# A graph layer on one core: the last node group of message passing split in two, and the aggregate cleared by GpSimd

### What is the reference?

```python
def _gru_cell(m, h, wih, whh, bih, bhh):
    i_r, i_z, i_n = jnp.split(m @ wih.T + bih, 3, axis=-1)
    h_r, h_z, h_n = jnp.split(h @ whh.T + bhh, 3, axis=-1)
    r = jax.nn.sigmoid(i_r + h_r)
    z = jax.nn.sigmoid(i_z + h_z)
    n = jnp.tanh(i_n + r * h_n)
    return (1.0 - z) * n + z * h

def _gated_graph_conv(x, src, dst, emask, W, wih, whh, bih, bhh):
    h = x
    for i in range(STEPS):                       # 3
        msg = (h @ W[i])[src] * emask[:, None]
        agg = jax.ops.segment_sum(msg, dst, num_segments=N)
        h = _gru_cell(agg, h, wih, whh, bih, bhh)
    return h

for t in range(T):                               # 3 edge types
    h_msg = h_msg + _gated_graph_conv(h, src, dst, (edge_type == t), conv_w[t], ...)
x = layernorm(h + h_msg) * gamma + beta
return jnp.where(x >= 0, x, 0.1 * x)
```

### Which lines change?

`SIZES` gets two groups of 112 nodes where one of 224 was, so a step has 9 groups and 54 units instead of 8 and 48, and the last step stores 15 pieces of output instead of 14; a group of 112 is one tile of rows, so the operations that worked on two tiles take `tiles_in(g, b)`. The clears of `agg` ahead of steps two and three move from ScalarE, where they stood between the units of the last group, to GpSimd, behind its last gather of the step and with the same waits. The parity of the state buffer that holds the second type's weights, and of the counts of stored rows, follows the odd number of groups. The plan's numbers of batches come out the same up to the last wide group but for a few slots in it, both reach 181 of 195 batches at the end of that group, and the remaining 14 come among the units of the first group of 112.

```diff
-SIZES = (2 * PT,) + (GW,) * (GROUPS - 1) + (2 * PT,)
+SIZES = (2 * PT,) + (GW,) * (GROUPS - 1) + (PT, PT)
...
 def halves(n):
+    g = n // TYPES % NG if n < TYPES * NG * (STEPS - 1) else n - TYPES * NG * (STEPS - 1)
+    return -(-SIZES[g] // (2 * PT))
+
+def tiles_in(g, b):
+    return min(2, SIZES[g] // PT - 2 * b)
...
+        def rows_stored(s, i):
+            return 16 * ((TYPES * NG * s + 1 - i) // 2)
...
-        def raw(t):
-            flat = (hn, hT[1], hn)[t][:, :, :, :].rearrange("p t k n -> p (t k n)")
+        def raw(s, t):
+            flat = (hn, hT[(s * NG + 1) % 2], hn)[t][:, :, :, :].rearrange("p t k n -> p (t k n)")
...
-            for c in range(2):
+            for c in range(tiles_in(g, b)):
                 for k in range(KC):
                     mm = e.transpose(ptr[:, c, k * P:(k + 1) * P], src[:, k, (2 * b + c) * PT:(2 * b + c + 1) * PT], ident[:, :])
...
-        def act_clear(e, s, g):
-            if s:
-                e.wait_ge(S["added"], s * MB)
-                e.wait_ge(V[s - 1]["done"], 1)
-                e.wait_ge(S["pz"], (s - 1) * UNITS + (g + 1) * NU)
+        def pool_clear(e, s, g):
+            e.wait_ge(S["added"], s * MB)
+            e.wait_ge(V[s - 1]["done"], 1)
+            e.wait_ge(S["pz"], (s - 1) * UNITS + (g + 1) * NU)
+            a, n = node_at(g), width(g) + (DT if g == 0 else 0)
+            e.memset(agg[:, :, a:a + n], 0.0).then_inc(S["cleared"], 1)
+
+        def act_clear(e, g):
             a, n = node_at(g), width(g) + (DT if g == 0 else 0)
             e.activation(agg[:, :, a:a + n], zero[:, 0:1].unsqueeze(2).to_broadcast([P, KC * TYPES, n]), ACT.Copy).then_inc(S["cleared"], 1)
...
-            e.activation(rows[:, 2 * b:2 * b + 2, 0:C], ptr[:, :, :], ACT.Copy).then_inc(S["rows_hi"], 1)
+            w = tiles_in(g, b)
+            e.activation(rows[:, 2 * b:2 * b + w, 0:C], ptr[:, 0:w, :], ACT.Copy).then_inc(S["rows_hi"], 1)
...
             @block.gpsimd
...
+                    if not last(s):
+                        for g in range(NG):
+                            pool_clear(e, s + 1, g)
...
             @block.scalar
...
-                        if not last(s) and UNITS - NU <= v < UNITS - 1:
-                            act_clear(e, s + 1, v - (UNITS - NU))
...
-                    if not last(s):
-                        for g in range(NU - 1, NG):
-                            act_clear(e, s + 1, g)
```

More of the change, by code:

```diff
@@ L980, in halves @@
 def halves(n):
-    if n < TYPES * NG * (STEPS - 1):
-        return SIZES[n // TYPES % NG] // (2 * PT)
-    return SIZES[n - TYPES * NG * (STEPS - 1)] // (2 * PT)
+    g = n // TYPES % NG if n < TYPES * NG * (STEPS - 1) else n - TYPES * NG * (STEPS - 1)
+    return -(-SIZES[g] // (2 * PT))
+def tiles_in(g, b):
+    return min(2, SIZES[g] // PT - 2 * b)
 def halves_before(n):
@@ L1089, in gnn @@
         pre_landed = [nc.alloc_semaphore(f"g{s}_pre_landed") for s in range(STEPS)]
-        ROWS = TYPES * NG // 2
         ROW_HALVES = halves_before(TYPES * NG * (STEPS - 1))
@@ L1097, in stored_before @@
         def stored_before(o):
-            return sum(32 if node_at(g) + 2 * (b + 1) * PT <= N else 48 for i, (g, b, u) in enumerate(ENDS[:o]) if i % 2 == o % 2)
+            return sum(32 if node_at(g) + (2 * b + tiles_in(g, b)) * PT <= N else 48 for i, (g, b, u) in enumerate(ENDS[:o]) if i % 2 == o % 2)
+        def rows_stored(s, i):
+            return 16 * ((TYPES * NG * s + 1 - i) // 2)
         def width(g):
@@ L1156, in pe_products @@
         def pe_products(e, s, t):
-            wi, wm = raw(t)
+            wi, wm = raw(s, t)
             e.wait_ge(w_type[t], 32 * (s + 1))
@@ L1331, in dve_lo @@
             e.wait_ge(S["rows_hi"], halves_before(n) + b + 1)
-            e.tensor_tensor(rows[:, 2 * b:2 * b + 2, C:2 * C], ptr[:, :, :], rows[:, 2 * b:2 * b + 2, 0:C], ALU.subtract).then_inc(S["rows_lo"], 1)
+            w = tiles_in(g, b)
+            e.tensor_tensor(rows[:, 2 * b:2 * b + w, C:2 * C], ptr[:, 0:w, :], rows[:, 2 * b:2 * b + w, 0:C], ALU.subtract).then_inc(S["rows_lo"], 1)
         def visit(v):
@@ L1346, in act_spreads @@
                 e.wait_ge(S["moments"], moments_at(o, k))
-                e.activation(spread[k][:, :], inverse[k][:, :], ACT.Sqrt).then_inc(S["spread"], 1)
+                w = tiles_in(*ENDS[o][:2])
+                e.activation(spread[k][:, 0:w], inverse[k][:, 0:w], ACT.Sqrt).then_inc(S["spread"], 1)
         def dve_moments(e, v, step):
             for o, k in visit(v):
-                g, b, _ = ENDS[o]
+                w = tiles_in(*ENDS[o][:2])
                 z = levels[:, 2 * (o % 2):2 * (o % 2) + 2, :]
@@ L1356, in dve_moments @@
                     e.wait_ge(S["outer"], o + 1)
-                for c in range(2):
+                for c in range(w):
                     step(e.bn_stats(stat[:, c, :], ptr[:, c, :] if k == 0 else z[:, c, :]))
-                for c in range(2):
+                for c in range(w):
                     step(e.bn_aggr(mean[k][:, c, :], stat[:, c, :]))
-                e.tensor_scalar(inverse[k][:, :], mean[k][:, :, 1], 1e-5, None, ALU.add).then_inc(S["moments"], 1)
+                e.tensor_scalar(inverse[k][:, 0:w], mean[k][:, 0:w, 1], 1e-5, None, ALU.add).then_inc(S["moments"], 1)
         def dve_level(e, v, step):
             for o, k in visit(v - 1):
+                w = tiles_in(*ENDS[o][:2])
                 z = levels[:, 2 * (o % 2):2 * (o % 2) + 2, :]
@@ L1367, in dve_level @@
                 e.wait_ge(S["spread"], moments_at(o, k))
-                step(e.reciprocal(inverse[k][:, :], spread[k][:, :]))
+                step(e.reciprocal(inverse[k][:, 0:w], spread[k][:, 0:w]))
                 if k == 0 and o >= 2:
                     e.wait_ge(out_store[o % 2], stored_before(o))
-                for c in range(2):
+                for c in range(w):
                     if k == 0:
@@ L1379, in dve_scale @@
             for o, (g, b, u) in enumerate(ENDS):
-                z = levels[:, 2 * (o % 2):2 * (o % 2) + 2, :]
+                w = tiles_in(g, b)
+                z = levels[:, 2 * (o % 2):2 * (o % 2) + w, :]
                 if u + 2 == v:
@@ L1383, in dve_scale @@
                     e.wait_ge(S["scales"], 32)
-                    step(e.tensor_tensor(z, z, scales[:, 0:1, :].to_broadcast([PT, 2, C]), ALU.mult))
-                    step(e.tensor_tensor(z, z, scales[:, 1:2, :].to_broadcast([PT, 2, C]), ALU.add))
+                    step(e.tensor_tensor(z, z, scales[:, 0:1, :].to_broadcast([PT, w, C]), ALU.mult))
+                    step(e.tensor_tensor(z, z, scales[:, 1:2, :].to_broadcast([PT, w, C]), ALU.add))
                 if u + 3 == v:
@@ L1388, in dve_scale @@
                     e.wait_ge(parked_in[o % 2], 16 * (o // 2 + 1))
-                    e.tensor_tensor(z, z, parked[:, 2 * (o % 2):2 * (o % 2) + 2, :], ALU.add).then_inc(S["outer"], 1)
+                    e.tensor_tensor(z, z, parked[:, 2 * (o % 2):2 * (o % 2) + w, :], ALU.add).then_inc(S["outer"], 1)
         def dve_reset_gate(e, s, v):
@@ L1451, in _ @@
                         for i in range(2):
-                            e.wait_ge(row_store[i], 16 * ROWS * s)
+                            e.wait_ge(row_store[i], rows_stored(s, i))
                     with e.Fori(0, rounds) as r:
@@ L1534, in _ @@
                     for o, (g, b, u) in enumerate(ENDS):
-                        a = node_at(g) + 2 * b * PT
+                        a, w = node_at(g) + 2 * b * PT, tiles_in(g, b)
                         if u == v:
@@ L1538, in _ @@
                                 e.wait_ge(out_store[o % 2], stored_before(o))
-                            e.dma_start(parked[:, 2 * (o % 2):2 * (o % 2) + 2, :], acc_rows[a:a + 2 * PT, :].rearrange("(a p) c -> p a c", p=PT)).then_inc(parked_in[o % 2], 16)
+                            e.dma_start(parked[:, 2 * (o % 2):2 * (o % 2) + w, :], acc_rows[a:a + w * PT, :].rearrange("(a p) c -> p a c", p=PT)).then_inc(parked_in[o % 2], 16)
                         if u + 5 == v:
                             e.wait_ge(S["outer"], o + 1)
-                            if a + 2 * PT <= N:
-                                e.dma_start(out[a:a + 2 * PT, :].rearrange("(a p) c -> p a c", p=PT), levels[:, 2 * (o % 2):2 * (o % 2) + 2, :]).then_inc(out_store[o % 2], 16)
+                            if a + w * PT <= N:
+                                e.dma_start(out[a:a + w * PT, :].rearrange("(a p) c -> p a c", p=PT), levels[:, 2 * (o % 2):2 * (o % 2) + w, :]).then_inc(out_store[o % 2], 16)
                             else:
@@ L1547, in _ @@
                             e.wait_ge(S["final"], o + 1)
-                            e.dma_start(xf[a:a + 2 * PT, :].rearrange("(a p) c -> p a c", p=PT), parked[:, 2 * (o % 2):2 * (o % 2) + 2, :]).then_inc(out_store[o % 2], 16)
+                            e.dma_start(xf[a:a + w * PT, :].rearrange("(a p) c -> p a c", p=PT), parked[:, 2 * (o % 2):2 * (o % 2) + w, :]).then_inc(out_store[o % 2], 16)
```

(4 more changed lines are left out.)

### Where does the old version spend its time?

One profiled execution on the slowest core, in us unless ns is written; L12 is line 12 of the kernel. 1 busy time (PEld: TensorE's weight loads), 2 busy tenths in 40 slices (PEclk: granted clock), 3 DMA queues, 4 the chain that ended last, 5 costly groups with the idle time before them and its releaser, 6 DMA issues. The chain is left out here.

```text
span 2980.5 us, 42072 instructions
## 1 busy us (share of the span) xinstructions
PE 2576.9 (86%) x13717; PEld 1678.8 (56%) x13717; DVE 1551.9 (52%) x3109; ACT 702.9 (24%) x1454; POOL 1369.1 (46%) x1412
## 2 busy tenths in 40 slices
PE   4898899778999988579999987689999886699998
PEld 3433555365555546355555546555555456599998
DVE  6798777445455545145555553356777664411111
ACT  2312000111111113211211114112222213264443
POOL 0000500056666663556666662566666640144443
PEclk8899899889999999789999998799999996799999
DMA  4400766334444443434444443334444435023332
GB/s 122 144 1 1 256 241 244 117 106 128 145 142 138 139 133 100 147 100 131 142 146 142 145 124 119 114 115 119 132 131 133 117 86 146 13 63 91 92 64 31
DMA packets 200470, 357.64 MB, mean 120 GB/s; under 512 B 28280, under 2 KB 155395, under 8 KB 200166
## 3 DMA queue, kind: packets, MB, share of 16 engines
q0 software_dynamic: 66864, 167.97, 20.8%
q1 hardware_dynamic: 129474, 183.27, 19.0%
q10 hardware_dynamic: 3956, 4.19, 0.6%
HBM read 289.25 MB, written 66.61 MB: 119 GB/s over the span
## 5 line engine op out<-in xcount | busy, mean ns | idle before, releaser
L1465 POOL DMA_INDIRECT xnT<-h_rows,idx x780 | 786.2, 1008 | 391.2 <-issue 203.7
L1138 PEld LDWEIGHTS g_pagg<-g_onehot,xnT 128*128 128x128 f16 x4680 | 313.2, 98 | 382.9 <-issue 372.9
L1138 PE MATMUL g_pagg<-g_onehot,xnT 128*128 128x126 f16 x4680 | 383.1, 220 | 152.2 <-issue 149.6
L1465 POOL DMA_INDIRECT xnT<-xn_rows,idx x366 | 366.5, 1001 | 202.2 <-issue 94.4
L1309 DVE TENSOR_TENSOR g_agg<-g_agg,g_pagg 128x252 f32 x585 | 243.5, 416 | 316.2 <-PE g_pagg L1138 109.6
L1312 DVE SCALAR_TENSOR_TENSOR g_onehot<-iota_keys,shift,keys 128x252 f16<-128x252 f16 x585 | 268.0, 474 | 0.7 <-issue 0.6
L1215 PE MATMUL g_pr<-g_agg,g_wc 128*128 128x448 f32 (+1 forms) x576 | 232.8, 526 | 24.4 <-DVE g_agg L1309 14.2
L1215 PE MATMUL g_pr<-g_hT,g_wh 128*128 128x448 f32 (+1 forms) x576 | 228.2, 516 | 27.0 <-issue 19.4
L1263 ACT ACTIVATE g_nT<-g_t,g_bi 128x448 f32<-128x448 f32 (+1 forms) x144 | 89.5, 622 | 646.3 <-DVE g_t L1406 387.0
L1215 PE MATMUL g_pi<-g_agg,g_wc 128*128 128x448 f32 (+1 forms) x576 | 231.0, 523 | 9.3 <-issue 6.8
L1215 PE MATMUL g_ph<-g_hT,g_wh 128*128 128x448 f32 (+1 forms) x576 | 230.0, 521 | 6.7 <-issue 6.1
(11 more groups left out here) (358 smaller groups left out, 3389.2 us busy)
## 6 DMA issues: line engine op xcount, KB each, us to landing
ma_R<-q_cols SPq DMA_DIRECT2D x27, 896.0 KB, 10.0
f_w<-in_L_ffn_W SPq DMA_DIRECT2D x16, 1024.0 KB, 7.6
h_cols<-g_hn SPq DMA_DIRECT2D x36, 448.0 KB
h_rows<-g_rows SPq DMA_DIRECT2D x36, 448.0 KB
g_hT<-h_cols SPq DMA_DIRECT2D x36, 448.0 KB
mix_R<-q_cols SPq DMA_DIRECT2D x15, 896.0 KB, 8.2
xnT<-h_rows,idx POOLq DMA_INDIRECT x780
ma_R<-q_cols SPq DMA_DIRECT2D x9, 1120.0 KB, 6.0
```

The lines of the kernel that those rows point to most:

```text
L1138: mm = e.matmul(pg[:, k * TYPES:(k + 1) * TYPES, :].rearrange("p t d -> p (t d)"), rows[:, c, o:o + P], hot[:, c, :], start=(c == 0 and pa ...
L1465: e.indirect_dma_start(ring[:, b % SLABS, c, :], None, tables[s], bass.IndirectOffsetOnAxis(ap=idx[:, o:o + 1], axis=0)).then_inc(landed[b ...
```

### How fast was the old version?

| what | value |
|---|---|
| time, median of 3 runs | 2978.89 us (2971.23 to 2979.9) |
| the profiled execution: own time, span | 2982.2 us, 2980.5 us |
| TensorE busy | 2576.9 us, 86% of the span |
| VectorE busy | 1551.9 us, 52% |
| ScalarE busy | 702.9 us, 24% |
| GpSimd busy | 1369.1 us, 46% |
| clears of the aggregate on ScalarE (L1250) | 20, median 2432 ns |
| all engines at the end of step one, 1150 to 1167 us | TensorE 11.20, VectorE 10.41, ScalarE 0.00, GpSimd 5.33 us busy of 17 |
| stretch 2444 to 2500 us, end of step three | TensorE 31.83, VectorE 46.24, ScalarE 16.73 us busy of 56 |

### What was predicted before the run?

The prediction took each step's end, 46.8 us of waiting and small units, as the limit, with waiting mostly swapped for fixed cost: -1 us likely in each of steps one and two, about -2 in three, -4 total: 2975 us, 2962 to 2990.

### Faster or slower?

The edit hardly moved the run time (+0.34%).

The changed kernel takes 2987.07 us (median of 34 runs, 2976.91 to 2996.1), the kernel before 2977.44 us (median of as many, 2966.01 to 2990.15): a ratio of 1.0034, 95% interval 1.0026 to 1.0042. It is slower by about 9.6 us, where 4 us less was forecast. The profiled execution has a span of 2987.6 us beside 2980.5.

What follows compares the result with a forecast made beforehand.

Steps and rivals of the forecast that it cites:

- The clears: Clearing moved from ScalarE to GpSimd: about 16 us, after the last add and before the last store lands, so hidden.
- the last term of the sum: Step three: DVE nearly full and given more small operations, but last output piece one tile instead of two: about -2 us.
- The first small group: First group of 112 nodes, with twelve batches and their adds among its units: 23 to 28 us, since DVE does both.
- The sum for the first two steps: End of steps one and two: 44 to 49 us against 46.8, so -3 to +2 us each, -1 likely.
- the second group and the drain: Second group of 112 nodes 18 us, then the drain 3 us, at a step's end.
- A small unit: One unit at 112 columns: estimated 2.8 us, with its turn about 3.0 instead of 5.
- The strongest way to slower: DVE, ScalarE, DVE chain holds 112-node units at 4 us, not 3: 36 us, a third hidden, 3000 us; slower given 0.23.

### Why was the prediction wrong?

The main cause of the 9.6 us is step three of the message passing. Its last group of 224 nodes was replaced by two of 112, and there two units of 112 take much longer than one of 224, because VectorE, with the gates, the sum over the types and the normalisation, is the busier engine and not TensorE. With the split undone in step three alone, the kernel was back at its time before (ratio 0.9995, interval 0.9985 to 1.0005): that the split costs there is shown. With the leftover batches put ahead of both small groups, the two groups and the output took 60.7 us behind the last add, where one group and the output had taken 50.0. Of these 10.7 us, 5.1 are VectorE's work on gates and sums, 77 operations instead of 41, 1.1 its normalisation, and 4.5 time in which it waits. That this division holds for the full change too, where the batches stand among the units, is argued from there and not shown. Step three grew by 6.6 us in the profiled execution and by 10 to 12 us between later runs on chips of equal speed.

- The step that failed was the last term of the sum: that in the third step, though VectorE is nearly full and gets more small operations, the last piece of one tile would leave about 2 us of gain. The first small group was taken as 23 to 28 us everywhere. In step three of the changed kernel it took 49.7 us from its first matmul to the last add, with VectorE busy 35.6 us and TensorE 32.3. It stands beside the two normalisation pieces of the wide group ahead of it, which are as large as before; with no batch in it, VectorE was busy 25.0 of its 27.8 us. The gain of a last piece of one tile is there, in a stretch behind the last add of 32.1 us instead of 50.0, but the last add came 24.5 us later.
- The sum for the first two steps, -3 to +2 us each, held: -0.6 and +0.4. In part this was luck. The first small group took 36.8 and 37.0 us there, not 23 to 28, and from its first matmul to the last store 58.9 us passed in step one, where 44 to 49 were forecast. What made up for it has no term in the sum: the first small group began 11.8 us earlier in the step than the wide group had ended before. The rest was as told: the second group and the drain were taken as 21 us and took 22.1. A small unit takes 2.7 to 2.9 us (its tanh operations on ScalarE start at 1195.11, 1197.79 and 1200.67), against 5.0 for one of 224, so twelve take a little more than six did. The stretch behind the last add lost 12.8 and 14.0 us, and the last add came 12.2 and 14.4 us later.
- The clears were rightly called hidden: 16 us of work on GpSimd, ended before the last store, and moved alone they made no difference (1.0005, 0.9995 to 1.0016). What was missed is that they protect the split: with the small groups and the clears left on ScalarE the kernel was 1.0064 (1.0048 to 1.0080) of before, and its first two steps 6.0 and 6.8 us longer than with the clears on GpSimd, since each clear of 2.43 us stood ahead of the first gate of a unit that otherwise takes 2.8 us.
- The strongest way to slower, units of 112 held at 4 us by the chain of VectorE and ScalarE in all three steps, came near in number in one step, but not by that mechanism: with the batches first, the units of the first small group in step three took 4.6 us each and those of the second 3.6, beside 5.2 for one of 224 in that step, and in the first group VectorE was full of work rather than waiting in a chain.
- Three explanations of step three were tried beyond the count of units. With its normalisation left out of both kernels, the split still cost 12.8 us in the medians and, from the last wide group on, 5.1 in the trace (2.1 and 1.5 in the first two steps). With ScalarE's table reloads taken away, about 1 to 4 us came back. With the batches taken out from among the small units, nothing clear of the noise did (ratio 1.0039 beside 1.0042). What is left is the cost of six more units and one more piece, part of it in VectorE's fixed cost per operation: two operations on 112 columns take 150 ns more than one on 224, and for the 36 gate and sum operations of one group of 224 that is an estimated 5.4 us, close to the 5.1 found. How much the normalisation adds, by standing in the queue ahead of adds, was not settled: the differences are as large as those between executions.

### What carries over to other kernels?

Halving the last group to shorten the end pays only where the engine that sets the pace of a unit gets through half the work in half the time; here a unit did nearly where TensorE set the pace (5.0 to 2.8 us), VectorE did not (386 to 268 ns an operation), and the step in which VectorE had the extra work paid for the split. Before splitting, read for each stage which engine is busy behind the last wait, not only how long that wait is. And a long operation that is free beside units of 5 us, like a clear of 2.4 us on ScalarE, need not be free beside units of 3 us.

### What did the runs show of the hardware?

- Clears on GpSimd beside VectorE did not slow it. VectorE's operations with two operands from SBUF took 0.27 to 0.28 us at 128x112 both while GpSimd cleared (1183 to 1197 us) and after it. The Trainium skill, "GPSIMD Engine Reference", Specifications, says that the two share SBUF interfaces, with contention where a VectorE instruction has two SBUF inputs; the measured durations show none in this case. A clear only writes SBUF; whether a GpSimd instruction that reads it would slow VectorE, no run here shows.
- A reload of ScalarE's table took 1.28 us and stood between its neighbours without a gap: the gate ahead of it ended at 2461.18, the load ran from 2461.20 to 2462.48, the square root began at 2462.50. The Trainium skill, "ScalarE: Activation LUTs", What ACT_TABLE_LOAD costs, adds a drain of about 1.38 us to each switch; no such gap stands in the trace here.
- A clear of 128x2688 elements in fp32 took 2342 ns on GpSimd and 2432 ns on ScalarE, nearly the same.
